# Strassen's seven products in place of eight for four projections of a Hawk and RWKV layer, in three of its four chunks

**Trace summary.** How to read it: one execution, slowest core, us unless ns; L and a number is a source line. 1 busy time by engine, 2 the same in 40 slices (tenths; PEclk the granted TensorE clock), 3 DMA queues, 4 the chain that set the end, 5 groups by cost and what they waited for, 6 DMA issues and landing times.

```text
span 1353.6 us, 18078 instructions; the slowest of 8 cores (1351.3 to 1353.6 us)
## 1 busy us (share of the span) xinstructions
PE 1328.5 (98%) x6092; PEld 607.0 (45%) x6216; DVE 739.4 (55%) x683; ACT 679.6 (50%) x741; POOL 181.4 (13%) x334
## 2 busy tenths in 40 slices
PE   5999999999999999999999999999999999999998
PEld 3444444444444444444444444444444444444444
DVE  3763278763376247785347605878525740667322
ACT  4756676810265568670036457776005554877400
POOL 4111101111111101011111111001111111110110
PEclk9999999999999999999999999999999999999999
DMA  8979849998522424659752242557966223223583
GB/s 210 212 166 185 197 92 211 232 208 189 162 74 76 149 77 117 179 97 189 179 159 74 76 151 72 151 140 138 179 159 186 73 84 94 82 70 59 82 152 109
DMA packets 62297, 185.83 MB, mean 137 GB/s; under 512 B 8576, under 2 KB 8576, under 8 KB 62208
## 3 DMA queue, kind: packets, MB, share of 16 engines
q0 software_dynamic: 35328, 100.68, 36.7%
q1 hardware_dynamic: 26880, 83.98, 20.2%
HBM read 197.19 MB, written 34.63 MB: 171 GB/s over the span
## 4 chain that ended last, share of the span: by engine, by line
PE 98%; DMA 1%; issue 1%; SPq 0%; POOL 0%; DVE 0%; DVEq 0%; POOLq 0%
PE pb L327 97%; DMA xa<-xt 1%; PE pb L339 0%; SPq L867 0%; PE pb L347 0%; POOL y L753 0%; DVE xa L508 0%; DVEq L507 0%; POOLq L767 0%
## 5 line engine op out<-in xcount | busy, mean ns | idle before, releaser
L327 PE MATMUL pb<-y,ring 128*128 128x512 bf16 x2258 | 495.5, 379 | 2.4
L327 PEld LDWEIGHTS pb<-y,ring 128*128 128x128 bf16 x2304 | 225.4, 98 | 271.9
L327 PE MATMUL pb<-xn,ring 128*128 128x512 bf16 x1504 | 330.8, 379 | 1.7
L327 PEld LDWEIGHTS pb<-xn,ring 128*128 128x128 bf16 x1536 | 150.1, 98 | 180.8
L618 ACT ACTIVATE u<-pb 128x1024 bf16<-128x1024 f32 x48 | 49.3, 1027 | 345.3 <-PE pb L327 342.7
L327 PE MATMUL pb<-xs,ring 128*128 128x512 bf16 x1004 | 221.3, 379 | 1.1
L462 DVE SCALAR_TENSOR_TENSOR tmp<-u,cv,tmp 128x1024 f32<-128x1024 bf16 x96 | 123.3, 1284 | 119.6 <-ACT tmp L623 114.5
L327 PE MATMUL pb<-gg,ring 128*128 128x512 bf16 x752 | 169.3, 379 | 0.8
L327 PEld LDWEIGHTS pb<-xs,ring 128*128 128x128 bf16 x1024 | 100.3, 98 | 120.8
L452 DVE SCALAR_TENSOR_TENSOR xs<-xn,cv,sh 128x1024 bf16<-128x1024 bf16 x32 | 41.1, 1285 | 198.0 <-ACT sh L602 197.6
L480 DVE TENSOR_TENSOR_SCAN tmp<-al,sc,tmp 128x1024 f32<-128x1024 f32 x48 | 112.8, 2351 | 7.8 <-DVE tmp L476 6.6
(11 more groups left out here) (78 smaller groups left out, 917.1 us busy)
## 6 DMA issues: line engine op xcount, KB each, us to landing
xa<-x SPq DMA_DIRECT2D x32, 512.0 KB, 9.5
out<-xa SPq DMA_DIRECT2D x31, 512.0 KB, 5.6
xt_sb<-xt SPq DMA_DIRECT2D x27, 512.0 KB, 7.4
ring<-lwi_s POOLq DMA_DIRECT2D x36, 384.0 KB, 3.3
ring<-lwg_s POOLq DMA_DIRECT2D x36, 384.0 KB, 3.3
xt_sb<-x SPq DMA_DIRECT2D x24, 512.0 KB, 8.2
ring<-wo POOLq DMA_DIRECT2D x32, 384.0 KB, 7.0
ring<-wi_s POOLq DMA_DIRECT2D x36, 256.0 KB, 2.9
```

Source lines behind the costliest of these rows:

```text
L327: mm = e.matmul(psum[bank_pair(n)][:, h * HT:(h + 1) * HT], w[:, k * 128:(k + 1) * 128], moving(k, h), start=(k == 0 and nm != "wo"), stop ...
```

**Timings so far.**

- time, median of 3 runs: 1354.83 us (lowest 1354.64 us)
- the profiled execution: time: 1355.13 us
- the profiled execution: span of its slowest core: 1353.6 us (cores: 1351.3 to 1353.6 us)
- TensorE matmul busy: 1328.5 us, 98%
- VectorE busy: 739.4 us, 55%
- ScalarE busy: 679.6 us, 50%
- GpSimd busy: 181.4 us, 13%
- granted TensorE clock: 1.0
- DMA share, u and g of chunk 0 (20 to 105 us): 0.90, at 189 GB/s
- DMA share, u and g of chunk 1 (355 to 438 us): 0.33, at 99 GB/s
- DMA share, i and a of chunk 1 (465 to 590 us): 0.41, at 114 GB/s
- DMA share, r, v and o of chunk 1 (590 to 690 us): 0.76, at 165 GB/s

**Computes.**

```python
xn = _layernorm(x, axis=-1)
x = x + _L0_attn_ref(xn, ...) + _L0_ffn_ref(xn, ...)

# _L0_attn_ref: D = 1024, H = 1536, 4096 tokens
gate = jnp.einsum('bsd,hd->bsh', x, Wg)
u = jnp.einsum('bsd,hd->bsh', x, Wi)
y = causal_depthwise_conv(u, conv_w, 4 taps) + conv_b
ig = jax.nn.sigmoid(jnp.einsum('bsh,gh->bsg', y, lru_Wi) + lru_bi)
rg = jax.nn.sigmoid(jnp.einsum('bsh,gh->bsg', y, lru_Wg) + lru_bg)
alpha = jnp.exp(-C_CONST * jax.nn.softplus(lam) * rg)
xbeta = jnp.sqrt(1.0 - alpha ** 2 + 1e-06) * ig * y
h = scan over tokens of h[t] = alpha[t] * h[t-1] + xbeta[t]
return jnp.einsum('bsh,dh->bsd', jax.nn.gelu(gate, approximate=False) * h, Wo)

# _L0_ffn_ref: xr, xk mix a token with the one before it
r = jax.nn.sigmoid(jnp.einsum('btc,dc->btd', xr, W_r))
k_act = jnp.square(jax.nn.relu(jnp.einsum('btc,dc->btd', xk, W_k)))
out = r * jnp.einsum('btc,dc->btd', k_act, W_v)
```

**Modification.** In chunks 1 to 3 the tiles of u, g, i and a are made in pairs. A pair (2m, 2m+1), the even and odd contraction tiles and the two halves of the tokens make a 2x2 block product, which is written as Strassen's seven products P1 to P7 (Winograd's form); each has half the contraction tiles and 512 columns. The products of neighbouring pairs are interleaved on TensorE, one of the older pair and one of the newer. ScalarE copies P1 into a second bank (`seed`) and P7 to SBUF (`keep_p7`), and VectorE adds twice per pair from a bank and the kept P7 into another bank. GpSimd makes the sums of weights during chunk 0 from the tiles in the ring and SyncE stores them in DRAM in bfloat16; the three weight blocks of a pair that are no sums are read in float32 and cast in each chunk, and so is k. VectorE makes the sums of xn (4 operations, in the tail of the chunk before) and of y (8 operations).

To make room, xn has one buffer instead of two, and all 8 tiles of the next chunk are normalized ahead of the first use of v; xk and xr have buffers of their own, and the sums of xn lie in xr, those of y in xa, the gates' buffers in xk. The residual tiles, in xa too, are loaded after the last product of i (chunks 1 to 3). The ring has 14 units of half a slot, of which a product takes one and a full tile two. The multiplication of gelu(g) with the scan moves from VectorE to GpSimd in chunks 1 to 3, between its weight loads. All of r's token shifts follow directly on k's tiles.

```diff
 XP = T + 16
 UP = T + 4
-RING = 7
-N_U, N_XT, N_XA, N_TMP, N_AL, N_TT, N_TG = 2, 3, 5, 2, 3, 3, 1
+UNIT = H // 2
+RING = 14
+N_U, N_XT, N_XA, N_TMP, N_AL, N_TT, N_TG, N_ST = 2, 3, 6, 4, 4, 4, 2, 4
...
+PROD = ("P1", "P7", "P6", "P2", "P5", "P4", "P3")
+S_AT = {"P7": 0, "P6": 1, "P5": 2, "P3": 3}
+T_AT = {"P7": 0, "P6": 1, "P5": 2, "P4": 3}
+PAIRS_A = [(kind, m) for m in range(NH // 2) for kind in "ug"]
+PAIRS_L = [(kind, m) for m in range(NH // 2) for kind in "ai"]
+NPAIR = len(PAIRS_A)
...
+def interleaved(pairs):
+
+    at = {7 * i + 2 * t: (kind, m, name)
+          for i, (kind, m) in enumerate(pairs) for t, name in enumerate(PROD)}
+    return [at[s] for s in sorted(at)]
...
+    rr = y[:, :].bitcast(F16)
+    ty = xa[:, :].bitcast(BF16)
+    staged = xa[:, :].bitcast(BF16)
+    txn = xr
+    tt = xk[:, 0:N_TT * T].bitcast(F16)
+    tg = xk[:, N_TT * T:(N_TT + N_TG) * T].bitcast(F16)
+    al3 = xk[:, 6 * T:8 * T].bitcast(F32)
+    sh = al012[:, 2 * T:3 * T]
...
+    def pair_slot(i, row):
+
+        return 2 * (i % 2) + (i // 2 % 2 if row == 1 else 1 - i // 2 % 2)
+
+    def bank(i, name):
+
+        row, h = {"C11": (1, 0), "C12": (1, 1), "C21": (2, 0), "C22": (2, 1)}[name]
+        return psum[pair_slot(i, row)][:, h * HT:(h + 1) * HT]
...
+        def pair_banks_free(c, kind, m, slot_):
+
+            i = pair_at(kind, m)
+            if i >= 2:
+                e.wait_ge({"u": a_w3, "g": a_gg, "a": a_tg, "i": a_ti}[kind],
+                          12 * c + 2 * (m - 1) + slot_ + 1)
+            elif kind in "ug":
+                e.wait_ge(v_o, 8 * (c - 1) + 4 + 2 * i + slot_ + 1)
+            else:
+                e.wait_ge(a_re, 8 * c + 4 + 2 * i + slot_ + 1)
...
+
+        def operand(kind, name, q):
+
+            if kind in "ug":
+                if name in T_AT:
+                    lo = (T_AT[name] * 4 + q) * HT
+                    return txn[:, lo:lo + HT]
+                return {"P1": xnv(2 * q, 0, HT), "P2": xnv(2 * q + 1, 0, HT),
+                        "P3": xnv(2 * q + 1, HT, HT)}[name]
+            if name in T_AT:
+                lo = (T_AT[name] * 6 + q) * HT
+                return ty[:, lo:lo + HT]
+            return {"P1": half(y, 2 * q, 0), "P2": half(y, 2 * q + 1, 0),
+                    "P3": half(y, 2 * q + 1, 1)}[name]
...
+        def product(c, kind, m, name):
+
+            i, n = pair_at(kind, m), pair_no(c, kind, m)
+            weights_landed(e, c, (kind, m, name))
+            if i == 0:
+                operand_ready(c, kind, name)
+            if name == "P1":
+                pair_banks_free(c, kind, m, 0)
+            elif name == "P7":
+                pair_banks_free(c, kind, m, 1)
+            elif name == "P6":
+                e.wait_ge(a_seed, n + 1)
+            elif name == "P5":
+                e.wait_ge(v_a1, n + 1)
+            elif name == "P3":
+                e.wait_ge(v_a2, n + 1)
+            into = bank(i, {"P1": "C11", "P2": "C11", "P7": "C21", "P4": "C21"}.get(name, "C12"))
+            w = wview(c, (kind, m, name))
+            nk = GEOM[MATRIX[kind]][1] // 256
+            fresh = name in ("P1", "P7")
+            for q in range(nk):
+                mm = e.matmul(into, w[:, q * 128:(q + 1) * 128], operand(kind, name, q),
+                              start=(fresh and q == 0), stop=(q == nk - 1),
+                              skip_group_check=True)
             mm.then_inc(p, 1)
...
+            if c > 0:
+                for kind, m, name in interleaved(PAIRS_A):
+                    product(c, kind, m, name)
...
+            if c > 0:
+                for kind, m, name in interleaved(PAIRS_L):
+                    product(c, kind, m, name)
+            else:
...
+        def sum_xn(c, n):
+
+            src = xn.rearrange("p (j n) -> p j n", j=ND)
+            b11, b12 = src[:, 0::2, 16:16 + HT], src[:, 0::2, 16 + HT:16 + T]
+            b21, b22 = src[:, 1::2, 16:16 + HT], src[:, 1::2, 16 + HT:16 + T]
+            t3, t2, t1, t4 = (txn.rearrange("p (t q n) -> p t q n", t=4, q=4)[:, t]
+                              for t in range(4))
+            if n == 0:
+                e.wait_ge(v_xn, 8 * c)
+                e.wait_ge(p, done[c - 1, ("r", ND - 1, 1)])
+                e.tensor_sub(t3, b22, b12).then_inc(v_tx, 1)
+            elif n == 1:
+                e.wait_ge(v_tx, 4 * (c - 1) + 1)
+                e.tensor_add(t2, t3, b11).then_inc(v_tx, 1)
+            elif n == 2:
+                e.tensor_sub(t1, b12, b11).then_inc(v_tx, 1)
+            else:
+                e.wait_ge(v_tx, 4 * (c - 1) + 2)
+                e.tensor_sub(t4, b21, t2).then_inc(v_tx, 1)
+
+        def sum_y(c, g, n):
+
+            src = y.rearrange("p (j n) -> p j n", j=NH)
+            b11, b12 = src[:, 6 * g:6 * g + 6:2, 0:HT], src[:, 6 * g:6 * g + 6:2, HT:T]
+            b21, b22 = src[:, 6 * g + 1:6 * g + 6:2, 0:HT], src[:, 6 * g + 1:6 * g + 6:2, HT:T]
+            t3, t2, t1, t4 = (ty.rearrange("p (t q n) -> p t q n", t=4, q=6)[:, t, 3 * g:3 * g + 3]
+                              for t in range(4))
+            base = 8 * (c - 1) + 4 * g
+            if n == 0:
+                if g == 0:
+                    for s in range(N_XA):
+                        e.wait_ge(d_o[s], 16 * len(range(s, 8 * c, N_XA)))
+                    for s in range(N_ST):
+                        e.wait_ge(d_st[s], 16 * (2 * NPAIR // N_ST))
+                e.wait_ge(v_y, 12 * c + 6 * g + 6)
+                e.tensor_sub(t3, b22, b12).then_inc(v_ty, 1)
+            elif n == 1:
+                e.wait_ge(v_ty, base + 1)
+                e.tensor_add(t2, t3, b11).then_inc(v_ty, 1)
+            elif n == 2:
+                e.tensor_sub(t1, b12, b11).then_inc(v_ty, 1)
...
+        def add_first(c, pairs, i):
+
+            kind, m = pairs[i]
+            n = pair_no(c, kind, m)
+            e.wait_ge(a_s7, n + 1)
+            e.wait_ge(p, done[c, (kind, m, "P6")])
+            e.tensor_add(bank(i, "C21"), bank(i, "C12"), s7_of(i)).then_inc(v_a1, 1)
+
+        def add_second(c, pairs, i):
+
+            kind, m = pairs[i]
+            e.wait_ge(p, done[c, (kind, m, "P5")])
+            e.tensor_add(bank(i, "C22"), bank(i, "C12"), s7_of(i)).then_inc(v_a2, 1)
...
+            else:
+
+                for i in range(NPAIR):
+                    j = i - 1 if i % 2 else i - 2
+                    add_first(c, PAIRS_A, i)
+                    if i % 2:
+                        conv(c, j, 2)
+                    elif j >= 0:
+                        conv(c, j + 1, 2)
+                        conv(c, j + 1, 1)
+                    add_second(c, PAIRS_A, i)
+                    if i % 2:
+                        conv(c, j, 1)
+                        conv(c, j, 0)
+                    elif j >= 0:
+                        conv(c, j + 1, 0)
+                    if i == 6:
+                        sum_y(c, 0, 0)
+                    elif i == 8:
+                        sum_y(c, 0, 1)
+                        sum_y(c, 0, 2)
+                    elif i == 10:
+                        sum_y(c, 0, 3)
+                for tap in (2, 1, 0):
+                    conv(c, NH - 1, tap)
+                for n in range(4):
+                    sum_y(c, 1, n)
...
+            for j in range(ND):
+                shift_r(c, j)
...
+            else:
+                for i in range(NPAIR):
+
+                    j = i - 3
+                    if i % 2 and j >= 0:
+                        weigh(c, j)
+                    add_first(c, PAIRS_L, i)
+                    if i % 2 and j >= 0:
+                        recur(c, j)
+                        weigh(c, j + 1)
+                    elif not last and i % 2 == 0 and i < 10:
+                        stats(c + 1, 3 + i // 2)
+                    elif not last and i == 10:
+                        scales(c + 1)
+                    add_second(c, PAIRS_L, i)
+                    if i % 2 and j >= 0:
+                        recur(c, j + 1)
+                for j in (NH - 2, NH - 1):
+                    weigh(c, j)
+                    recur(c, j)
             if not last:
-                for j in range(4):
+                for j in range(ND):
                     normalize(c + 1, j)
             for kind, j in TAIL:
                 if kind == "v":
                     gated(c, j)
-                    if not last and j < 4:
-                        normalize(c + 1, 4 + j)
+                    if not last:
+                        if j < 4:
+                            sum_xn(c + 1, j)
+                        shift_k(c + 1, j)
                 elif kind == "o":
                     output(c, j)
...
+        def seed(c, pairs, i):
+
+            kind, m = pairs[i]
+            e.wait_ge(p, done[c, (kind, m, "P1")])
+            e.activation(bank(i, "C12"), bank(i, "C11"), AF.Copy).then_inc(a_seed, 1)
+
+        def keep_p7(c, pairs, i):
+
+            kind, m = pairs[i]
+            n = pair_no(c, kind, m)
+            if n >= 2:
```

(145 more changed lines are left out.)

522 lines of the change are left out of this document (288 added, 234 removed).

**Forecast.** TensorE, busy for 98% of the span, was taken to bound the kernel: 1355 - 78 (products) + 9 (u and g) + 9 (seam) + 4 (i and a) + 24 (tails) = 1323 us, range 1288 to 1366 us.

**Effect.** Change in run time: +5.2%.

The changed kernel takes 1426.56 us (median of 4 runs), against 1354.74 us for the kernel before: the ratio is 1.0524, 95% interval 1.05 to 1.0548. It is 5% slower. Where a run of a kernel fell in the chip's slower state (here one of the four, 1568.5 us), it stands in the median and not in the ratio, which compares fast runs with fast runs. The span of the profiled core is 1422.1 us, where it was 1353.6 us.

A forecast was written before the change was run, and what follows sets the result against it.

The forecast's parts named there:

- TensorE bounds the kernel, and 360 matmuls of 0.216 us are 78 us less: Chunks 1 to 3, u, g, i and a: one product in eight goes, 78 us less on TensorE's path.
- Waits in u and g, 9 us: In u and g, TensorE waits for a bank of u: 0.5 us for each pair of u, 9 us in all.
- The seam from k to i and a, and waits within, 13 us: ScalarE's first copy of P1 comes late, 3 us per chunk, 9 us; table loads and copies in i and a, 4 us.
- The tails, 24 us: Three tails: eight tiles normalized before v's first gating make o's first tile 6 to 10 us late, 24 us.
- Chunk 0, nothing in the sum: Chunk 0: no term in the sum; GpSimd's sums holding up its weight loads appeared only in the slower case.
- The strongest way to the other side: Late weights in chunk 0 (30 us) and later u and g (15 us each): 1398 us; slower by over 2%, 0.13.

**Why the prediction was wrong.**

The kernel is 5% slower (1426.6 against 1354.7 us), where 1323 us was forecast. **The main cause of the measured outcome is two costs outside the products that were set far too low.** In the three tails, where VectorE prepares the next chunk, TensorE waits for the first gating of v: with VectorE's order put back to four normalizations ahead and four between, and the feature loads issued ahead of the residual loads, the kernel took 1365.4 us, 61 us less. And in chunk 0 GpSimd's additions of weights hold up VectorE and GpSimd's own work: with single fills with zeros in their place (which leaves the sums out) the kernel took 1384.3 us, 42 us less. With both taken away it took 1326.5 us, 0.977 of the kernel before (0.973 to 0.980). That this is near the 1323 us forecast is luck: by the forecast's terms without its 24 us for the tails that run would have taken 1299 us (1355 - 78 + 9 + 9 + 4). The stages with the products gave 36 us, and not the 56 us that the forecast counts on.

Point by point:

- *TensorE bounds the kernel, and 360 matmuls of 0.216 us are 78 us less.* Right as a term, though TensorE then stood idle for 135.5 us and no longer bounded the kernel throughout: inside the products TensorE ran without a gap for long stretches (384 matmuls of i and a in 83 us of chunk 1, 0.216 us each). The saving is there, and was spent elsewhere.
- *Waits in u and g, 9 us.* Nearly right. The three stages took 76.4, 77.3 and 75.2 us against 72.5 us for seven eighths of the former time, 11.3 us over. The wait at the bank of u's second tile was 0.3 us at a time, where 0.5 us for each pair of u had been taken; three waits for weights add 2.8 us, and the rest is spread thin.
- *The seam from k to i and a, and waits within, 13 us.* Too low. The three stages of i and a took 120.1, 120.6 and 115.6 us against 108.8 us, 29.9 us over. The seam's wait for ScalarE's copy was 1.4 us, shorter than taken; what was left out are both ends of the stage, where no second pair is there to fill the time between an addition and the product that needs it (2.2 to 2.6 us behind the first pair's addition, up to 3.4 us ahead of the last product), and the slower matmuls behind such waits (24 took 7.03 us behind a wait of 2.2 us in chunk 1, and 5.34 us elsewhere; the granted clock of that stage was 0.98).
- *The tails, 24 us.* The right mechanism with too small a size: 63.8 us against before (29.8, 18.3 and 15.7), 61 us by the run that undoes it. The step had counted normalizations and three load slots with the landing time of before. It missed that the residual loads, which the change moves to the end of the stage, are queued ahead of the fourth feature tile: with only VectorE's order undone the kernel took 1389.4 us, and the queue's order was worth the other 24 us. And it priced only the waits. Behind them TensorE's matmuls ran at a lower granted clock: 24 matmuls of o took 7.83 us behind the 27.1 us wait in chunk 0, where they take 5.34 us later in the same tail. In the whole kernel TensorE was busy for 1286.6 us, and for 1270.0 us with the same matmuls once both large costs were taken away.
- *Chunk 0, nothing in the sum.* This step failed: 42.5 us were lost there ahead of the tail (15.7 in u and g, 1.6 in k, 25.2 in i and a). The prediction named GpSimd's sums only as the way to the other side and put them down to late weight loads. With each addition replaced by two fills, about as long as an undisturbed addition, the kernel took 1394.2 us, so the length of the additions costs 10 us of the 42 that they cost over single fills. The other 32 us are the meeting with VectorE: in the trace an operation of VectorE with both inputs in SBUF and an addition of GpSimd do not run at once. A VectorE operation of 1.2 us, issued during the first of GpSimd's gapless additions, stood through three of them and took 5.68 us, and GpSimd's fourth then took 2.45 us in place of 1.65. The convolution step went from 1284 to 2271 ns, GpSimd's additions from 1.17 and 1.65 us to 1.52 and 2.03 us. With fills, which read nothing, VectorE stayed at 1284 ns, whether the fills kept GpSimd for 62 or for 179 us. The Trainium skill has this rule in "SBUF — State Buffer", section "Who interferes with whom": a VectorE instruction with two SBUF inputs contends with a GpSimd instruction that reads SBUF, and not with one that only writes it. The traces agree on both halves.
- *The strongest way to the other side, 1398 us: late weight loads, 30 us in chunk 0 and 15 us in each later one.* It had the right stage and too small a price, and its other half did not come: the products waited for weights for 2.8 us in all, though three of a pair's seven blocks come in float32 through a ring half as deep in time.

With what they measured, the terms add up: 1355 - 78 + 11 + 30 + 64 + 42 = 1424 us, against 1426.6 us.

The meeting reached TensorE by two chains. In u and g of chunk 0, ScalarE waits for VectorE's stretched token shifts and convolutions ahead of u's evictions, and TensorE waited 10.4 us for these. In i and a of chunk 0 the statistics of the next chunk's tokens, which stand behind VectorE's stretched scans, came late, ScalarE stood 32.4 us at the deviation, and TensorE 22.8 us. A late token load is not part of it: with the token loads queued ahead of the stores of the sums, that wait was 22.7 us.

That the occupation of GpSimd matters beside the meeting is shown by a run with three fills for each addition, which kept GpSimd for 209 us with the gaps between them, where the stretched additions kept it for 174 us: VectorE was undisturbed and the kernel still took 1434.8 us, as weights and statistics came late. So the same lateness can be had by either road, and that run alone would have put the cause in the wrong place; it took the two fills, at the undisturbed length, to divide the 42 us.

What stays open is how far the change can be brought. Made on VectorE, with the mended tail, the sums gave 1354.4 us, no difference from before (0.997 to 1.000), with an 18.9 us wait in chunk 0's tail that comes from the order of stores and rows on SyncE's queue; that order was not tried otherwise.

**What to carry to other kernels.**

When work is taken off a bound engine, the helpers' new work belongs in the sum at the place where it runs, even in a stage that the change seems to leave alone: here chunk 0 and the tails lost more than the products gave. Before elementwise work goes to GpSimd, ask what VectorE does at that time: where its operations read two operands from SBUF and meet an addition, one engine stands while the other works, and every in-order queue behind them inherits the delay. And a buffer that is given a second use (here the one of the residual tiles, which holds the sums of y until the last product of i) moves its transfers to another place in the queue: follow the order on the DMA queue as well as that on the engine.

**What the runs showed of the hardware.**

- VectorE with two inputs in SBUF waited through three GpSimd additions in a row (5.68 us for an operation of 1.2 us); GpSimd's fills left it at 1284 ns.
- GpSimd adds 512 columns of bfloat16 in 1.17 us and 768 in 1.65 us undisturbed; VectorE took 0.42 and 0.56 us for the same, with both inputs in bfloat16, while operations of 1024 columns with a float32 operand took it 1.22 us.
- From 299.6 to 361.4 us, with a wait of 27.1 us at its end, the granted clock of TensorE was 0.82 on average (1 is 2.4 GHz, and its lower level, 1.2 GHz, is 0.5), and over the next stretch of v and o (361 to 426 us) 0.96; that stretch took 64.7 us. In the run in which the large waits were gone, the granted clock of the profiled core was 0.995 over the whole span. A wait of TensorE cost more than its own length: 24 matmuls behind the 27.1 us wait took 7.83 us in place of 5.34 us.
- With three of seven weight blocks in float32 the DMA engines were busy for 0.84 of u and g in chunk 1 (0.33 before), and the products waited 2.8 us for them in three chunks.
